# Edge tiles of 124 rows for 128 in the two gather loops of a two-layer graph network

## The edit

A tile holds 124 edges in partitions 0 to 123; partitions 124 to 127 are padding that is written once. The tile count goes from 832 to 864 and the iterations from 26 to 27. All tiles stay 128 partitions wide on the compute engines; only the gather's row list and destination, and the loads of the edge lists, shrink to 124.

```diff
+T = 124
-    QUADS = -(-E // (P * QT * SLOTS)) * SLOTS
+    QUADS = -(-E // (T * QT * SLOTS)) * SLOTS
-    FULL = E // P
+    FULL = E // T
...
-            first = (FULL // P) * P * P
-            full = (FULL % P) * P
-            sp.wait_ge(s_pad, 4)
+            first = (FULL // P) * P * T
+            full = (FULL % P) * T
+            sp.wait_ge(s_pad, 5)
...
-                sp.dma_start(d[:, 0:FULL // P, :], e[0:first].rearrange("(c p e) -> p c e", p=P, e=P)).then_inc(s_edges, 16)
+                sp.dma_start(d[:, 0:FULL // P, 0:T], e[0:first].rearrange("(c p e) -> p c e", p=P, e=T)).then_inc(s_edges, 16)
...
-                                    rows[:, s, j, :], None, table,
-                                    bass.IndirectOffsetOnAxis(ap=idx_stage[:, s // HALF, c:c + 1], axis=0),
+                                    rows[0:T, s, j, :], None, table,
+                                    bass.IndirectOffsetOnAxis(ap=idx_stage[0:T, s // HALF, c:c + 1], axis=0),
...
-                v.memset(raw[:, k, CH - 1, :], pad).then_inc(s_pad, 1)
-            v.memset(raw_w[:, CH - 1, :], 0.0).then_inc(s_pad, 1)
+                v.memset(raw[:, k, :, :], pad).then_inc(s_pad, 1)
+            v.memset(raw_w[:, :, :], 0.0).then_inc(s_pad, 1)
+            v.memset(rows[P - 32:, SLOTS - 2:, :, :], 0.0).then_inc(s_pad, 1)
...
-            ch.step(v.tensor_copy(first_i, dst_f[0:1, 0:TILES:QT]))
+            ch.step(v.tensor_scalar(first_i, dst_f[0:1, 0:TILES:QT], float(N - 1), None, ALU.min))
```

More of the change, by code:

```diff
@@ L57, in bass_gnn @@
     GROUPS = BLOCKS // GB
-    assert BLOCKS % GB == 1 and GROUPS % 2 == 0 and (QUADS - 1) * QT * P < E
-    FULL = E // P
+    assert BLOCKS % GB == 1 and GROUPS % 2 == 0 and TILES <= CH * P
+    FULL = E // T
     NW = (BLOCKS + 1) * P
@@ L339, in _ @@
                 e = e if k < 3 else e.rearrange("e a -> (e a)")
-                sp.dma_start(d[:, 0:FULL // P, :], e[0:first].rearrange("(c p e) -> p c e", p=P, e=P)).then_inc(s_edges, 16)
[L341 to L344, removed]
+                sp.dma_start(d[:, 0:FULL // P, 0:T], e[0:first].rearrange("(c p e) -> p c e", p=P, e=T)).then_inc(s_edges, 16)
+                sp.dma_start(d[0:FULL % P, FULL // P, 0:T],
+                             e[first:first + full].rearrange("(p e) -> p e", e=T)).then_inc(s_edges, 16)
+                sp.dma_start(d[FULL % P:FULL % P + 1, FULL // P, 0:E - FULL * T],
+                             e[FULL * T:E].rearrange("(p e) -> p e", p=1)).then_inc(s_edges, 16)
             sp.dma_start(w_ab[:, :, :], w_msg[0:2 * C, :].rearrange("(k p) c -> p k c", p=P)).then_inc(s_wab, 16)
```

## The program it belongs to

```python
# layer 0
msg  = relu(concat(x[src], x[dst], dist) @ W_msg + b_msg)
aggr = segment_sum(msg, dst)
h0   = x @ W_res + relu(concat(x, aggr) @ W_upd + b_upd)
x    = layernorm(x + h0)
# layer 1
h    = einsum('ni,rio->rno', x, W)                  # 8 relations
msgs = h[edge_type, src] / counts[edge_type, dst]
out  = segment_sum(msgs, dst) + x @ root + bias
x    = layernorm(x + mish(batchnorm(out)))
```

## Where the time went without the edit

| what | value |
|---|---|
| time, median of 2 runs | 2424.95 us (2424.16 to 2425.74) |
| time of the profiled execution | 2424.84 us |
| span of the profiled execution | 2423.1 us |
| granted TensorE clock, mean | 0.734 |
| TensorE busy | 1566.8 us (65%) |
| VectorE busy | 1155.2 us (48%) |
| ScalarE busy | 784.4 us (32%) |
| GpSimd busy | 1644.6 us (68%) |
| bytes read and written in memory | 128.04 MB and 39.05 MB |

### One profiled run, no edit

One profiled execution on the slowest core, in us unless ns is written; L12 is line 12 of the kernel. 1 busy time (PEld: TensorE's weight loads), 2 busy tenths in 40 slices (PEclk: granted clock), 3 DMA queues, 4 the chain that ended last, 5 costly groups with the idle time before them and its releaser, 6 DMA issues.

```text
span 2423.1 us, 45907 instructions
## 1 busy us (share of the span) xinstructions
PE 1566.8 (65%) x10949; PEld 1363.3 (56%) x10950; DVE 1155.2 (48%) x4740; ACT 784.4 (32%) x1741; POOL 1644.6 (68%) x1734
## 2 busy tenths in 40 slices
PE   5288887778777877788795555555555555555532
PEld 4187776777667777677443544544545454544431
DVE  5376565656565656565564333332323232323245
ACT  2022222222222222222464333333333333333346
POOL 3657777777777777777005777777777777777742
PEclk9687788887988888888897566566666666666655
DMA  4612222222222222222583111211212121111211
GB/s 134 135 54 58 65 58 64 58 66 58 65 58 65 58 65 57 65 58 74 191 304 115 52 53 52 53 52 52 53 52 53 52 53 52 52 53 52 53 31 53
DMA packets 126165, 172.70 MB, mean 71 GB/s; under 512 B 42405, under 2 KB 92465, under 8 KB 126145
## 3 DMA queue, kind: packets, MB, share of 16 engines
q0 software_dynamic: 54240, 112.37, 17.8%
q1 hardware_dynamic: 71904, 60.10, 8.0%
HBM read 128.04 MB, written 39.05 MB: 69 GB/s over the span
## 4 chain that ended last, share of the span: by engine, by line
POOL 46%; issue 20%; PE 15%; DMA 7%; DVE 6%; ACT 3%; DVEq 1%; POOLq 1%; SPq 0%; ACTq 0%
POOL rows L483 46%; PE bank L606 4%; PE bank L678 4%; DMA rows<-src_rows,idx_stage 4%; PE bank L576 2%; PE bank L610 2%; PE bank L588 2%; DMA rows<-rel_rows,idx_stage 2%; DVE pre L943 1%; DMA win_mem<-win_mem 1%; ACT msg L754 1%; DVE pre L953 1%; ACT msg L750 1%; PE bank L659 1%; PE bank L673 1%
## 5 line engine op out<-in xcount | busy, mean ns | idle before, releaser
L483 POOL DMA_INDIRECT rows<-src_rows,idx_stage x832 | 799.5, 961 | 267.4 <-issue 238.2
L606 PE MATMUL bank<-onehot,msg 128*128 128x128 f32 x3328 | 646.9, 355 | 505.9 <-ACT msg L754 417.2
L483 POOL DMA_INDIRECT rows<-rel_rows,idx_stage x832 | 787.5, 947 | 262.4 <-issue 262.4
L606 PEld LDWEIGHTS bank<-onehot,msg 128*128 128x128 f32 x3328 | 558.6, 254 | 536.9 <-ACT msg L754 440.8
L970 DVE TENSOR_TENSOR agg<-agg,bank 128x128 f32 x416 | 119.1, 286 | 781.0 <-PE bank L606 645.0
L576 PE MATMUL bank<-ident,onehot 128*128 128x128 f32 x1664 | 352.1, 358 | 210.1 <-DVE types L932 154.5
L754 ACT ACTIVATE msg<-rows,edge_w 128x128 f32<-128x128 f32 x832 | 265.5, 390 | 452.7 <-DMA rows<-rel_rows,idx_stage 413.8
L576 PEld LDWEIGHTS bank<-ident,onehot 128*128 128x128 f32 x1664 | 261.2, 187 | 238.0 <-issue 187.1
L931 DVE TENSOR_SCALAR onehot<-node_iota,rel 128x128 f32<-128x128 f32 x1664 | 379.5, 302 | 30.6 <-issue 30.6
L742 ACT CAST onehot_t<-bank 128x512 bf16<-128x512 f32 x416 | 242.3, 583 | 456.8 <-PE bank L576 424.4
L943 DVE SCALAR_TENSOR_TENSOR pre<-w_dist,dist,rows 128x128 f32<-128x128 f32 x832 | 236.8, 346 | 250.9 <-DMA rows<-src_rows,idx_stage 250.8
(11 more groups left out here) (158 smaller groups left out, 857.1 us busy)
## 6 DMA issues: line engine op xcount, KB each, us to landing
rel_rows<-hs SPq DMA_DIRECT2D x49, 512.0 KB, 2.7
rows<-src_rows,idx_stage POOLq DMA_INDIRECT x832, 2.5
rows<-rel_rows,idx_stage POOLq DMA_INDIRECT x832, 2.5
upd_rows<-hs SPq DMA_DIRECT2D x26, 256.0 KB
rows<-in_x_dram SPq DMA_DIRECT2D x24, 256.0 KB, 3.0
rows<-upd_rows SPq DMA_DIRECT2D x12, 512.0 KB, 4.4
hs<-in_x_dram SPq DMA_DIRECT2D x26, 128.0 KB
src_rows<-rows POOLq DMA_DIRECT2D x12, 256.0 KB, 2.8
```

Of the source, the lines that this page charges most:

```text
L483: nc.gpsimd.indirect_dma_start(rows[:, s, j, :], None, table, bass.IndirectOffsetOnAxis(ap=idx_stage[:, s // HALF, c:c + 1], axis=0),).the ...
L606: ins = nc.tensor.matmul(bank[4 + b][:, 0:P], msg[:, b, j, :], onehot[:, s % 4, j, :], start=(j == 0), stop=(j == QT - 1))
```

## A guess before measuring

GpSimd's issue of gathers was taken to bound both loops. With layer 0 saving less once TensorE binds, the terms were 2425 - 75 - 80 + 2 = about 2270 us, range 2150 to 2510 us.

## Timing with the edit

New time over old: 1.2795, so slower.

The changed kernel takes 3102.42 us (3102.31 to 3102.53, 2 runs) where the kernel before takes 2424.95 us: ratio 1.2795, 95% interval 1.277 to 1.2821. It is slower by 677 us.

A forecast was written before the change was run, and what follows sets the result against it.

The forecast's parts named there:

- GpSimd's gathers set the pace of both loops: Both loops: GpSimd issues gathers without pause, 832 taking 1067 us in layer 0 and 1050 us in layer 1.
- The price of 64 more gathers: Both loops: 32 more gathers each at an unchanged 1.27 us, 81 us in all, all on the path.
- 2 us for padding: Ahead of the loops: padding and edge loads add about 2 us.
- The dealing: Gathers' queue: 128 rows deal evenly to 16 engines, 124 only to four, with 31 rows each.
- The transfers were not the limit: Gathers' queue: 1.0 us of engine time a gather on each of four engines still fits in 1.12 us.
- The step that failed: Both loops' gathers: the part of 0.95 us that goes by engine shrinks, giving 0.82 us a gather.
- The rival that was named: Gather cost on GpSimd fixed whatever rows and engines; 64 more come on top, 2,500 us; slower by over 2% had 0.37.
- a gather of 0.90 us: Both loops: the case between forecast and rival, said to give 2,424 us.

## Afterwards

### Why the prediction was wrong

The outcome, 3102 us, lies outside the predicted range of 2150 to 2510 us, and on the other side of no change from the predicted 2270 us.

**What held.** GpSimd's gathers set the pace of both loops, before and after: the gathers' busy and idle time grew by 673 us and the kernel by 677 us. The price of 64 more gathers was put at 81 us, and 2 us for padding; with 27 iterations and tiles of 124 edges, but gathers of 128 rows again, the kernel took 2509.9 us, 86 us above the kernel before. The dealing was also read rightly: 128 rows go to 16 engines, eight each, and 124 rows go to four with 31 each, as the packets' sizes show. The transfers were not the limit, as was said: the gathers' queue took 16.2% of the time of 16 engines where it took 17.8%, and GpSimd waited 4.6 us in all for a free row buffer, against 6.7 us before.

**The step that failed.** The prediction took a part of the gather's 0.95 us to go by the number of engines, so that fewer engines made it cheaper, 0.82 us; it had no row for this and said so. The gather went the other way, to 1.29 us. The gather's time on GpSimd follows the number of rows that each used engine gets. The packets show the filler that goes with it: with 124 rows all 16 shares (what one DMA engine gets of a gather) were 31 entries long, four with rows and twelve with words of 4 bytes, instead of 8 entries. Sixteen row counts, in turn in the kernel before, bore the rule out: 845 ns at one row a share, 963 ns at eight, 1285 ns at 31 and 2548 ns at 127, near 0.83 us plus 13.5 ns for each row of a share, within 80 ns.

**The main cause, in the kernel's time.** The kernel is slower because GpSimd needs longer for each of its 1728 gathers when the 124 rows go to four engines. A gather's median went from 944 to 1290 ns, and 1728 x 0.346 us = 598 us. Adding four padding rows to each gather and nothing else took the kernel from 3102.4 to 2509.9 us, 593 us. The rest, about 85 us of the 677, is the extra iteration and the padding. With 120 rows a gather (15 engines, eight rows each) the kernel took 2574.8 us, so most of it isn't that the row count is no multiple of 16, nor that it is below 128.

**The rival that was named.** The prediction's strongest way to slower was a gather of fixed cost, with 64 more of them on top, 2500 us. It is right for the iterations: with gathers of 128 rows it came out at 2510 us. It was blind to a gather that becomes dearer with fewer rows. Slower had a chance of 0.37, but for that reason alone. Both the forecast and this rival left the same case out: that dealing to fewer engines lengthens the longest share, and that GpSimd pays by that length.

**A sum that does not come out.** The prediction says that a gather of 0.90 us would give 2,424 us. With the 0.30 us between gathers that it uses for 0.82 us, 1728 x 1.20 = 2074 us in place of 2117 us gives about 2385 us. Nothing else rests on it.

The Trainium skill, page "DMA: Bandwidth & Descriptors", section "Why a DMA increments its semaphore by 16 and not by 1", says that the number of engines is the largest one up to 16 that divides the slowest dimension of both sides (sizes of 1 aside), and that a DMA issued by GpSimd has all 16 engines add to the semaphore whatever its shape. This case agrees with the first, with shares of 31 rows for 124 and of eight for 120, and fits the second, with 16 packets of 4 bytes per gather at either 128 or 124 rows. By the second rule, fewer engines for the rows are not fewer queues to serve, so the part that the prediction let shrink with the engines need not shrink.

**What stays open.** GpSimd's time goes neither by the rows alone nor by the filler alone. From 16 to 96 rows on 16 engines there is no filler, and 16 rows more cost 19 ns, (941 - 845) / 5. From 113 to 127 rows on one engine, one row more, with a filler word in each of 15 other shares, costs 13 ns, (2548 - 2371) / 14. What the two have in common is one more entry in each of the 16 shares. The runs don't tell whether GpSimd spends the time on 16 entries or on one step for all of them. Nor is it shown why 120 rows cost 38 ns more than 128 at the same eight a share (13 ns where the row counts took turns), or why 126 rows (1033 ns) cost 66 ns more than 117 (967 ns) at nine.

### What to carry to other kernels

Where GpSimd's gathers bound a loop, price one by its fixed part and by the rows that one engine gets (the rows divided by their largest divisor up to 16), and not by its rows in all: 16 rows cost 0.85 us here, 128 rows 0.96 us and 127 rows 2.55 us. Fill all 128 rows, with padding rows if the data end earlier, since four rows more saved 0.35 us a gather, and a smaller tile also buys more gathers. When a row count changes, compare the packets per gather and their sizes before trusting the byte count: here 80 packets in place of 32 pointed at the cause.

### What the runs showed that was not expected

- A gather that deals to fewer engines is padded. With 124 rows, 48 of its 80 packets carried filler, 124 bytes for each of twelve shares, and with 120 rows there was one such packet of 32 bytes.
- The time from issue to landing went from a median of 2.5 to 3.7 us with 124 rows: 0.35 us of it is the longer instruction, the rest came behind it. With 128 rows restored it was 2.5 us.
- VectorE's one-hot comparisons took 367 ns in the mean after the change and 302 ns before, with a median of 281 ns in both and a maximum of 799 for 532 ns; with 128-row gathers and all else of the change the mean was 303 ns, with 120-row gathers 295 ns. Where sixteen row counts took turns, with gathers of up to 2.55 us, the mean was 513 ns and the maximum 1910 ns. So the long gathers and not the 27th iteration lengthen some VectorE work; how, no run here isolates. Most of it costs nothing here, since VectorE waits for rows.
- The granted TensorE clock, a mean over its two levels of 1.2 and 2.4 GHz, was 0.83 of the higher one in a stretch of layer 0 before, 0.71 in one after, and 0.83 again with 128-row gathers. TensorE was thinner in work after (73% of the stretch busy for 78%), and the products that add the messages up took 395 ns for 355, and 355 again with 128-row gathers. So the lower clock came and went with the slow gathers, and TensorE's share of the chain that ended last fell from 15% to 10%.
